# Three projection stages of an attention layer joined into one, tile by tile, with small moves in the edge stage

## The edit

The q, k and v projections of a layer become three phases of one stage with one block. The weight comes in four chunks; those of q and k are loaded at the start and that of v when q's phase is over, into the room that q's had. ScalarE and VectorE split a weight chunk by chunk between the last tile of one phase and the first of the next, and TensorE starts on the first chunk. x is now split one tile at a time in all phases. For each tile ScalarE waits for the matmuls of tile n, evicts its bank, and then splits tile n + 2. In the edge stage the softplus's two halves lie in one tensor of 96 rows, so that one matmul makes a filter; the filters have two PSUM buffers, the look-ups one instead of two, and the sums of a group go ahead of the next group's filters.

```diff
@@ l0_edges @@
-    mag = sb("mag", [F, 2, GROUP * PARTS])
-    hidden = sb("hidden", [F + 1, 2, GROUP * PARTS])
-    half = sb("half", [F, 1])
+    hidden = sb("hidden", [3 * F, 2, GROUP * PARTS])
+    half = sb("half", [3 * F, 1])
...
-    psW = ps("psW", 1, [128, GROUP, 4 * F])[0]
+    psW = ps("psW", 2, [128, GROUP, 4 * F])
...
+    looks, places = ps("psG", 1, [128, 512])[0], ps("psP", 1, [128, 512])[0]
+    psG, psP = looks[:, 0:GROUP * COLS].rearrange("p (j c) -> p j c", j=GROUP), places[:, 0:2 * TILES]
...
-                    nc.tensor.matmul(psW[0:PARTS, j], hidden[:, g % 2, cols], W.w2[:, 0:4 * F], start=True, stop=False)
-                    last = nc.tensor.matmul(psW[0:PARTS, j], mag[:, g % 2, cols], W.w2[0:F, 0:4 * F], start=False, stop=True)
+                    last = nc.tensor.matmul(psW[g % 2][0:PARTS, j], hidden[:, g % 2, cols], W.w2[:, 0:4 * F], start=True, stop=True)
...
                     hidden_of(g + 2)
+                sums(g)
                 if g + 1 < GROUPS:
                     filters(g + 1)
-                sums(g)
...
-                small = mag[:, g % 2]
+                small = hidden[2 * F:3 * F, g % 2]
@@ project @@
-def project(chip, sb, ps, T, xT, weight, bias, table, scores, normalise):
...
+    w_high = sb("w_high", [128, KC, D], F32R)
+    def room(name):
+        with nc.sbuf_tensor(chip.unique(f"{name}_raw"), [128, KC, D], F32) as raw:
+            pass
+        return raw, sb(f"{name}_low", [128, KC, D], F32R)
+    rooms = [room("w_even"), room("w_odd")]
+    w_raws, w_lows = ([rooms[phase % 2][n] for phase in range(3)] for n in range(2))
+    q_rows = sb("q_rows", [PARTS, SLOTS, D])
+    k_rows = w_raws[1][0:PARTS]
+    bias_row = T.weight[:].rearrange("p h t -> p (h t)")[:, 0:D]
+    x_high, x_low = (sb(n, [128, 2, KC, PARTS], F32R) for n in ("x_high", "x_low"))
+    row = sb("row", [PARTS, 2, D])
...
-    with ExitStack() as stack:
-        raw = stack.enter_context(nc.sbuf_tensor(chip.unique("w_raw"), [128, KC, D], F32))
-        with nc.Block() as block:
...
-            @block.scalar
-            def _(act):
-                nc.scalar.activation(w_high[:], raw[:], ACT.Copy).then_inc(s["w_ready"], 1)
-            @block.vector
-            def _(dve):
-                nc.vector.tensor_tensor(w_low[:], raw[:], w_high[:], ALU.subtract).then_inc(done, 1)
...
-    STEP = 2 if scores is None else 1
-    x_high, x_low = (sb(n, [128, 2, KC, STEP * PARTS], F32R) for n in ("x_high", "x_low"))
-    row = sb("row", [PARTS, 2, D])
-    if scores is not None:
-        on_pool, on_vector_tile, on_vector_end, on_tensor_end, on_scalar_end, load_q = scores(chip, sb, ps, T)
...
+            def load_weight(phase):
+                for c in range(KC):
+                    sp.dma_start(w_raws[phase][:, c], weights[phase][c * 128:(c + 1) * 128]).then_inc(w_in[phase % 2][c], 16)
...
+            load_weight(0)
+            sp.dma_start(bias_row, bias.unsqueeze(0).to_broadcast([PARTS, D])).then_inc(s["bias_in"], 16)
+            load_weight(1)
...
+            sp.wait_ge(s["w_room_free"], 1)
+            sp.sem_inc(s["w_room_free"], -1)
+            load_weight(2)
+            for t in range(TILES):
+                store(1, t, row_out if t < TILES - 2 else last_out)
+                if t % 2 == 1 and t < TILES - 2:
+                    store_q(t // 2)
...
+            def split(phase, t, b):
+                if normalise and phase == 0:
+                    act.wait_ge(s["x_normed"], 1)
+                    act.sem_inc(s["x_normed"], -1)
+                nc.scalar.activation(x_high[:, b], xT[:, :, ds(t * PARTS, PARTS)], ACT.Copy).then_inc(s["high_done"], 1)
+            def split_weight(phase):
+                for c in range(KC):
+                    act.wait_ge(w_in[phase % 2][c], 16)
+                    act.sem_inc(w_in[phase % 2][c], -16)
+                    nc.scalar.activation(w_high[:, c], w_raws[phase][:, c], ACT.Copy).then_inc(s["w_high_ready"], 1)
+            def read_by_pe():
                 act.wait_ge(s["psP_ready"], 1)
                 act.sem_inc(s["psP_ready"], -1)
-                if n % STEP == STEP - 1:
-                    act.sem_inc(s["split_free"], 1)
+            def evacuate(phase, n):
+                b = n % 2
                 act.wait_ge(row_out[b], ROWS_DMA)
                 act.sem_inc(row_out[b], -ROWS_DMA)
                 nc.scalar.activation(row[:, b], psP[n][0:PARTS], ACT.Copy).then_inc(adone, 1)
                 act.wait_ge(adone, 1)
                 act.sem_inc(adone, -1)
                 act.sem_inc(s["psP_free"], 1)
-                act.sem_inc(row_ready[b] if bias is None else chip.sem("to_bias"), 1)
+            split(0, 0, 0)
+            split_weight(0)
+            split(0, 1, 1)
+            for phase in range(3):
+                with act.Fori(0, TILES // 4 - 1) as i:
+                    for n in range(4):
+                        read_by_pe()
+                        evacuate(phase, n)
+                        split(phase, i * 4 + n + 2, n % 2)
                 for n in range(4):
-                    evacuate(i * 4 + n, n)
-                    if n % STEP == STEP - 1:
-                        split(i * (4 // STEP) + n // STEP + 2, n // STEP % 2)
-            for n in range(4):
-                evacuate(TILES - 4 + n, n)
-                if STEP == 1 and n < 2:
-                    split(TILES - 2 + n, n)
+                    read_by_pe()
+                    if n < 2:
+                        evacuate(phase, n)
+                        split(phase, TILES - 2 + n, n)
+                    elif phase < 2:
+                        if n == 3:
+                            if phase == 0:
+                                act.sem_inc(s["w_room_free"], 1)
+                            split_weight(phase + 1)
+                        split(phase + 1, n - 2, n - 2)
+                    if n >= 2:
+                        evacuate(phase, n)
...
+            for phase in range(2):
+                first = normalise and phase == 0
+                if first:
                     norm(0)
                     norm(1)
+                split(0, 0)
+                split_weight(phase)
+                if first:
+                    norm(2)
+                split(1, 1)
+                if first:
+                    norm(3)
+                with dve.Fori(0, TILES // 2 - 2) as i:
                     for b in range(2):
+                        split(i * 2 + b + 2, b)
+                        if first:
+                            norm(i * 2 + b + 4)
                 for b in range(2):
+                    split(TILES - 2 + b, b)
+            split(0, 0)
+            split_weight(2)
+            for t in range(TILES):
+                if t + 1 < TILES:
+                    split(t + 1, (t + 1) % 2)
+                on_vector_tile(dve, t)
+            on_vector_end(dve)
 
...
+            def eight_tiles(w_low, first):
                 for k in range(8):
-                    b, j = k // STEP % 2, k % STEP
+                    b = k % 2
                     if k % 2 == 0:
                         pe.wait_ge(s["psP_free"], 2)
                         pe.sem_inc(s["psP_free"], -2)
-                    if j == 0:
-                        pe.wait_ge(s["split_ready"], 1)
-                        pe.sem_inc(s["split_ready"], -1)
-                    parts = [(x, w, c) for c in range(KC)
-                             for x, w in ((x_high, w_high), (x_high, w_low), (x_low, w_high))]
-                    for n, (x, w, c) in enumerate(parts):
-                        last = nc.tensor.matmul(psP[k % 4][0:PARTS], x[:, b, c, j * PARTS:(j + 1) * PARTS], w[:, c], start=n == 0,
-                                                stop=n == len(parts) - 1)
+                    pe.wait_ge(s["split_ready"], 1)
+                    pe.sem_inc(s["split_ready"], -1)
+                    for c in range(KC):
+                        if first and k == 0:
+                            pe.wait_ge(s["w_split"], 1)
+                            pe.sem_inc(s["w_split"], -1)
+                        for n, (x, w) in enumerate(((x_high, w_high), (x_high, w_low), (x_low, w_high))):
+                            last = nc.tensor.matmul(psP[k % 4][0:PARTS], x[:, b, c], w[:, c], start=c == 0 and n == 0,
+                                                    stop=c == KC - 1 and n == 2)
                     last.then_inc(s["psP_ready"], 1)
+            for phase in range(3):
+                eight_tiles(w_lows[phase], True)
+                with pe.Fori(0, TILES // 8 - 1):
+                    eight_tiles(w_lows[phase], False)
+            on_tensor_end(pe)
@@ program @@
-            for weight, bias, table, scores in ((A.wq, A.bq, T.q, None), (A.wk, None, T.k, None),
-                                                (A.wv, None, T.v, scores_and_softmax)):
-                with chip.stage() as stage:
```

(229 more changed lines are left out.)

48 lines of the change are left out of this document (10 added, 38 removed).

## The computation

```python
# first block, per edge (F = 32)
h = ssp(f_ij @ W1 + b1)              # ssp(x) = softplus(x) - log 2
Wij = (h @ W2 + b2) * rcut_ij[:, None]
# attention block, L = 2 layers, D = 512, H = 8, DH = 64
for l in range(L):
    q = ((x @ Wq[l].T + bq[l]) * scaling).reshape(n, H, DH)
    k = (x @ Wk[l].T).reshape(n, H, DH)
    v = (x @ Wv[l].T).reshape(n, H, DH)
    scores = jnp.einsum('ehd,ehd->eh', q[tgt], k[srcidx])
    ...                               # softmax over the edges of a target, weighted sum of v[srcidx]
```

## The kernel as it stood

| what | value |
|---|---|
| median of 3 runs | 3860.9 us (3853.57 to 3861.99) |
| the profiled execution's own time | 3846.83 us |
| its span in the profile | 3844.9 us |
| PE (TensorE matmul) busy | 2936.0 us, 76% |
| DVE (VectorE) busy | 1974.7 us, 51% |
| ACT (ScalarE) busy | 1547.5 us, 40% |
| POOL (GpSimd) busy | 1660.8 us, 43% |
| q, k and v matmuls (line 1592) | 3 groups of 1920, 773.3 + 763.4 + 761.6 us busy |
| mean granted TensorE clock | 0.853 of full speed |

### One profiled run, no edit

The page is one execution under the profiler, slowest core; times in us unless marked ns, Lnnn a source line. Parts: engine busy times, 40 slices in busy tenths (PEclk is TensorE's granted clock), DMA queues, the critical chain, the costliest instruction groups (busy, mean ns, idle before and its releaser), DMA issues. The chain is left out here.

```text
span 3844.9 us, 56522 instructions
## 1 busy us (share of the span) xinstructions
PE 2936.0 (76%) x12808; PEld 2231.2 (58%) x12808; DVE 1974.7 (51%) x3858; ACT 1547.5 (40%) x2497; POOL 1660.8 (43%) x1341
## 2 busy tenths in 40 slices
PE   3648785677698997993996597989979939966843
PEld 2425564455576775662885455767756628854433
DVE  3635443555221123665664595642246656645988
ACT  3634353677333333331332522433333313335265
POOL 2327764111244224662884063432246628831611
PEclk8656566788799999996998798999989969988965
DMA  6845553676232566882444852336668824457567
GB/s 204 264 168 109 100 108 54 195 218 196 70 93 89 174 183 193 237 237 83 129 130 126 189 178 89 93 95 181 184 197 238 244 68 130 130 140 183 173 205 222
DMA packets 353652, 605.07 MB, mean 157 GB/s; under 512 B 168881, under 2 KB 180534, under 8 KB 336006
## 3 DMA queue, kind: packets, MB, share of 16 engines
q1 hardware_dynamic: 169368, 433.08, 37.7%
q0 software_dynamic: 183488, 165.52, 18.2%
q10 hardware_dynamic: 650, 5.00, 0.4%
HBM read 314.48 MB, written 303.18 MB: 161 GB/s over the span
## 5 line engine op out<-in xcount | busy, mean ns | idle before, releaser
L1592 PE MATMUL psP<-w_high,x_high 128*125 128x512 f32 x1920 | 773.3, 403 | 157.8 <-PEq L1588 155.7
L1592 PE MATMUL psP<-w_high,x_low 128*125 128x512 f32 x1920 | 763.4, 398 | 0.0
L1592 PE MATMUL psP<-w_low,x_high 128*125 128x512 f32 x1920 | 761.6, 397 | 0.0
L1547 DVE TENSOR_TENSOR x_low<-xT,x_high 128x1000 fp32r<-128x1000 f32 (+1 forms) x320 | 300.7, 941 | 782.8 <-DVEq L1545 782.8
L1493 ACT ACTIVATE row<-psP 125x512 f32<-125x512 f32 x480 | 287.4, 599 | 753.4 <-ACTq L1492 753.3
L1592 PEld LDWEIGHTS psP<-w_high,x_high 128*125 128x125 f32 x1920 | 358.9, 187 | 292.8 <-issue 207.1
L1592 PEld LDWEIGHTS psP<-w_high,x_low 128*125 128x125 f32 x1920 | 358.9, 187 | 92.7
L1592 PEld LDWEIGHTS psP<-w_low,x_high 128*125 128x125 f32 x1920 | 359.6, 187 | 85.8
L1539 POOL TENSOR_TENSOR row<-row,bias_row 125x512 f32<-125x512 f32 x160 | 208.5, 1303 | 297.0 <-POOLq L1538 297.0
L1483 ACT ACTIVATE x_high<-xT 128x1000 fp32r (+3 forms) x320 | 266.0, 833 | 159.9 <-ACTq L1478 133.3
L1633 POOL DMA_INDIRECT k_rows<-k,src_i x160 | 231.0, 1444 | 190.1 <-issue 130.9
(11 more groups left out here) (310 smaller groups left out, 5418.3 us busy)
## 6 DMA issues: line engine op xcount, KB each, us to landing
q<-row SPq DMA_DIRECT2D x160, 224.0 KB
k<-row SPq DMA_DIRECT2D x160, 224.0 KB
v<-row SPq DMA_DIRECT2D x160, 224.0 KB
attn_rows<-agg SPq DMA_DIRECT2D x40, 896.0 KB
x_rows<-x_rows SPq DMA_DIRECT2D x80, 448.0 KB
agg_l<-xT SPq DMA_DIRECT2D x40, 448.0 KB
agg<-xT SPq DMA_DIRECT2D x20, 896.0 KB
xin_d<-in_x SPq DMA_DIRECT2D x40, 448.0 KB
```

The source lines that it names most:

```text
L1547: nc.vector.tensor_tensor(x_low[:, b], xs, x_high[:, b], ALU.subtract).then_inc(s["split_ready"], 1)
L1592: last = nc.tensor.matmul(psP[k % 4][0:PARTS], x[:, b, c, j * PARTS:(j + 1) * PARTS], w[:, c], start=n == 0, stop=n == len(parts) - 1)
```

## A guess before measuring

TensorE was taken to set the pace in q and k. Hand-overs 64 us, less 56 us for the tile loop and late stores, plus 12 us in v and 15 us in the edge stage: 35 us less, 3826 us, range 3785 to 3864 us.

## On the chip

Run time went up by 0.73%.

The changed kernel took 3885.28 us (median of 4 runs, 3883.15 to 3891.98) beside 3858.68 us before: a ratio of 1.0073, 95% interval 1.0055 to 1.0091. It is slower by 0.7%, where 3826 us were forecast. The profiled execution took 3891.98 us.

A forecast was written before the change was run, and what follows sets the result against it.

The forecast's parts named there:

- way round: Tile loop: from the start of the last matmul to the end of x_low 3.17 us, about 3.0 us covered by tile n + 1.
- the cost of the tile loop: q and k: splitting x per tile loses 0.1 us per tile, 8 us in a q or k phase.
- late row stores: k: ScalarE's waits for a bank and row buffer, absorbed by two-tile buffers before, now reach TensorE, some 12 us per phase.
- TensorE sets the pace in q and k: q and k stages before the change: 432 matmuls in 100 us, 2.78 us for a tile's 12.
- The hand-overs between the projections: Between projections: TensorE's stops for loading and splitting weights mostly go, 32 us a layer with q's earlier start, 64 us for two.
- v's dropped semaphore steps: v, already split per tile: dropping the steps for the free split buffer wins perhaps 6 us a layer, 12 us in the sum.
- q to k: Between q and k: only one weight chunk, put at 2 us, is split before TensorE goes on; gives back 16 us.
- k to v: Between k and v: about 12 us back, less because k's gathers need the whole table stored and v goes at their pace.
- The start of q: Start of q's phase: an earlier start gives some 4 us a layer.
- The edge stage gives 15 us: Edge stage: half the filter matmuls and earlier sums may give 15 us, as GpSimd mostly sets its pace.
- The strongest way to the other side: q and k: late row stores stop TensorE, 320 tiles lose 0.3 us or more, about 3866 us; slower by over 0.2%: 0.14.

The follow-up runs named there:

- run 18: Not a label: 18 counts evictions in "in that run 18 of 68"; the run is the changed kernel without the store of q by edge, 3876.29 us, ratio 1.003.

## Looking back

### Why the prediction was wrong

The main cause of the slowdown is the split of x one tile at a time, behind the eviction. A tile in q or k must wait until ScalarE has evicted the tile two before it and split x_high, and VectorE has made x_low, while only one tile's matmuls (2.78 us) hide that. In q this way round takes 3.63 us from the start of the last matmul, and 3.03 us are hidden; q went from 2.79 to 3.13 us a tile and k from 2.80 to 3.16 us. Over 80 tiles, two projections and two layers that is (0.34 + 0.36) x 160 = 112 us. Two runs show it. The one-tile split alone, put into the kernel before, made it 111 us slower (3967.81 against 3856.86 us). And the changed kernel with x split ahead of the eviction, nothing else, ran at 2.80 us a tile in q and k of the first layer and took 3798.59 us, 1.7% less than before.

**The step that failed** is the cost of the tile loop. The prediction put it at 0.1 us a tile, 8 us in a q or k phase, with 12 us more in k for late row stores: 56 us for two layers. It cost 112 us, and those 56 us are nearly all of the 59 us between the forecast 3826 us and the measured 3885 us. The mechanism was named, its size was three times too small in q (0.34 us a tile, 27 us a phase). The way round was put at 3.17 us less 0.1 us, from rows of the v stage. Measured in q it is 3.63 us: two steps were shorter by 0.16 us together, the step from x_high to x_low took 0.88 us instead of 0.77 us, the 0.14 us from the end of x_low to the matmul had been left out, and x_low took 1.05 us instead of 0.68 us beside GpSimd's addition of the bias, which the v stage doesn't have. A way round that is 0.6 us too long shows as about half of that per tile, as only every second tile waits. With the addition of the bias left out, q's tile fell from 3.13 to 2.96 us.

The other steps:

- TensorE sets the pace in q and k of the kernel before, at 2.78 us a tile: right, 432 matmuls in 100 us before. In the changed kernel it no longer does, with 385.
- Late row stores cost k another 12 us a phase: of the right kind, and 18 us in size. k's way round alone gives 2.94 us a tile, 11 us a phase over the 2.80 us of before, and it took 3.16 us, 18 us more over 80 tiles. Without the store of q by edge the tile took 3.07 us, which explains 7 us of the 18. The rest is open; in that run 18 of 68 evictions in k still began over 0.75 us after the last matmul's start.
- The hand-overs between the projections give 32 us a layer, 64 us in all, and v's dropped semaphore steps 12 us more: the total was nearly right, its parts less so. The edge stage alone gave 16 us and the one-tile split cost 111 us, so of a net 27 us of loss the joined stage must have given back about 111 - 16 - 27 = 68 us against 76 us forecast (if the parts add up).
- Of these parts, q to k was to give 16 us: TensorE's first wait fell from 18.36 to 1.90 us, but up to 4.7 us came back in two stalls just behind it.
- k to v was to give 12 us and v's tiles 6 us a layer. TensorE's wait of 17.75 us became 1.82 us, and v's phase grew from 268.4 to 272.6 us, which leaves 11.7 us of the 18 us in layer 1; in layer 2 it is 5.7 us (the wait fell from 17.78 to 1.83 us, the phase grew from 264.2 to 274.5 us). The phase grew by a stall of 12.04 us two tiles on: k's first gather started at 1506.36 us, 8 us after v's first matmul, its scores at 1513.41 us, and the third tile's x_low is queued behind them. v's tiles behind the stall took 3.17 us instead of 3.25 us in layer 1, about the gain forecast, and 3.21 instead of 3.20 us in layer 2.
- The start of q was to give 4 us a layer. In layer 1 q's first matmul came at 984.06 us, 3.3 us sooner than with the edge stage's change alone (987.39 us). In layer 2 the time from v's last matmul to q's first fell from 586.1 to 575.2 us, 11 us.
- The edge stage gives 15 us: right in size, 16 us with it alone. That GpSimd mostly sets its pace, the reason given, was not tested.
- The strongest way to the other side, a pitch over 3.1 us and 0.3 us lost on 320 tiles, is what happened, and its 3866 us lay near the 3885 us measured. But its reason, late stores in q and k, was not the main one: q, where the eviction began 0.61 us after the last matmul's start in nearly every tile and so waited for no store, lost nearly as much as k.

### What to carry to other kernels

When a double-buffered input is cut into smaller steps, write down the whole way round from "the last matmul has read the buffer" to "the next input is ready", each engine step and each gap between them, and set it against the matmuls of the one step that hides it; where it is longer, about half the excess is paid on every tile (here 0.34 us for 0.60 us). On the engine that serves both, put what TensorE waits for (the next split) ahead of what only frees an output bank, as long as there are spare banks; here that order was worth 2.4% of the kernel. A joined stage hides the weights, but not a dependence on a whole table that the next phase gathers from.

### What the runs showed of the hardware

VectorE's x_low, which reads two tensors in on-chip memory (SBUF), ended about 0.54 us after GpSimd's bias addition ended, three times in a row in the changed kernel's q phase (1101.60 to 1102.15, 1104.33 to 1104.86, 1107.86 to 1108.40), and took 0.94 to 1.05 us. Over the steady part of that phase it is 0.52 to 0.55 us in all of 63 tiles. Without the addition x_low took 0.68 us and the pitch fell from 3.13 to 2.96 us. It looks like a wait for GpSimd to finish and not like both going slower. That agrees with the Trainium skill, SBUF — State Buffer, section "Who interferes with whom": a VectorE instruction with two SBUF inputs contends with a GpSimd instruction that reads SBUF, and the ports that they share are an exclusive lock. In the first layer of the kernel with the split ahead of the eviction x_low started before the addition, and took 0.68 us with the addition in place. The normalising on VectorE met it too. In the second layer of that kernel the four instructions that normalise a tile took 2.08 us in 34 of the 36 cases where the addition ran beside them and 1.10 us where it didn't, and the addition took up to 1.80 us instead of 1.29 us.

TensorE's idle time between projections also cost clock. In the kernel before, the first matmul behind 17.75 us of idle before v took 0.76 us, and the granted clock was at its lower level (0.50, 1.2 GHz) up to 1494 us, 4 us into v: nine matmuls started 0.44 us apart on average instead of 0.23 us. In the changed kernel, behind 1.82 or 1.90 us of idle, the first matmul took 0.46 us, as behind a short stall in the steady part, and the granted clock stayed at 1.00. But behind the stall of 12.04 us two tiles into v it was 0.76 us at a granted 0.50 again, and behind the 2.83 us two tiles into k 0.71 us at 0.53, so part of that gain was lost again.
